# The token phase moved into the opening of the attention program, and maxima taken one turn ahead in seven of a turn's nine steps

## The chip, the core and the metric

The kernel runs on one core of a Trainium2 chip. The metric is the device time of one execution in microseconds (us). Inside the core, TensorE (PE) multiplies matrices into PSUM banks, VectorE (DVE), ScalarE (ACT) and GpSimd (POOL) work on tiles in SBUF and PSUM, and SyncE (SP) issues the DMA transfers. Each engine runs its own queue in order, and semaphores tie the queues together.

## What is computed

The input is x of 2 x 128 x 48 x 48, that is two batches of L = 2304 positions with 128 channels. First comes a convolution-like block with two S6 scans (one forward, one over the reversed sequence), then attention with 8 heads of width 128 over the 2304 tokens of a batch, then 8 experts of which two are chosen for each token. Cut to its core:

```python
x = x + Wp @ s6_forward_and_reverse(Wx @ group_norm(x) + bx) + bp
t = tokens(x)                                   # 2 x 2304 x 128
h = layer_norm(t)
A = softmax(q(h) @ k(h).T / sqrt(128))          # 8 heads, 2304 x 2304
t = t + concat_heads(A @ v(h)) @ w_out + b_out
t = t + top_2_of_8_experts(layer_norm(t))
```

## The kernel before

The program runs in phases: weights, stem, the scan of batch 0, then for each of the two batches a token phase and an attention phase, then the experts. The scan of batch 1 is spread over the attention turns of batch 0 (`scan=True`), so these turns carry more work than those of batch 1.

The **token phase** (`token_phase`) goes over the 18 tiles of 128 tokens in six groups of three. For a group PE sums the tokens from the two scan halves and the residual xres (t_ps), DVE adds the bias rows and takes the layer norm's statistics (L662 to L675), ACT takes the square root and writes the normalized tokens xh and their 16-bit part tok_hi (L707, L712), PE transposes xh, ACT and DVE split the transpose into xT_hi and xT_lo (L701, L687), and POOL writes tok_lo and adds the output bias to t. It has four PSUM banks for the sums and four for the transposes.

The **attention phase** (`attention_phase`) consists of NF = 48 turns T: eight heads times six blocks of W = 384 queries. A turn has KP = 9 steps kp, and a step two tiles of 128 keys. For a tile PE issues three matmuls of scores (L894 to L896: 16-bit high and low parts), one of maxima (L906) and, three steps later (LAG), three of the weighted sum (L919 to L921). ACT takes the exponentials from the scores twice, as p_hi and p (L1021, L1022); POOL writes p_lo, the difference (L1141).

The maxima of a turn are taken ahead of it, so that the exponentials get a shift. A maxima matmul has queries on partitions; DVE reduces each over 384 keys (`max_parts`, L1101). There are two banks for them, so that a maxima matmul waits for the reduction of the one two before it (semaphore max_part_ready). When all 18 of a turn are in, DVE takes the whole maximum (L1092) and writes its negative, max_neg (L1094); PE turns that into a row (`max_row`, L866) in the bank misc, and ACT puts the row into q_hi (take_row), for which the turn's first scores wait. Here, maxima of turn T + 2 (MLEAD = 2) run beside turn T, two in each step, and before turn 0 there are four turns without scores in which only the maxima of turns 0 and 1 and the first projections of queries run.

Other work of a turn, all of it through the one bank misc: `project` (L833, queries of four turns ahead, step 0; ACT takes q_hi, DVE q_lo), `sum_y` (L850, step 2, the scan's outputs of the turn before; DVE adds them in add_y, L1060), `max_row` (step 4), and `output` (L881, step 6; DVE scales and adds it in add_output, L1067 and L1071). In the last six turns of a batch add_output is followed by statistics for the next layer norm.

The scan of batch 1 puts eight steps into each turn: ACT makes the decay, DVE multiplies (`times_b`, L1035) and scans (`advance`, L1048), POOL multiplies the state by c (`times_c`, L1128). times_b and advance stand in steps 0 to 7 of DVE's order, times_c one step later ahead of p_lo. SP loads xres of batch 1 first, and then the pairs of scan rows.

The order on every engine is the order of the loops in the program; no scheduler changes it. On DVE a step is written as follows:

```python
for j in range(2):
    reduction of maxima 2*kp + j
    times_b if j == 0 else advance
q_lo (step 0) / add_y (step 2) / add_output (step 6)
```

Of the kernel before, what the change touches and what calls it, by code (L numbers as in the profile page):

```python
# [13 lines left out]
P = 128  # L14
# [23 lines left out]
MLEAD = 2  # L38
# [5 lines left out]
XR = 4  # L44
SCALE = float(P) ** -0.5
# [543 lines left out]
def token_phase(nc, m, s, b):  # L589

    t, u, ur, xres, ident = s["t"][:, b * NT:(b + 1) * NT, :], s["u"], s["ur"], s["xres"], s["ident"]
    tok_hi, tok_lo, xT_hi, xT_lo = s["tok_hi"], s["tok_lo"], s["xT_hi"], s["xT_lo"]
    tps = m.ps(f"t_ps_{b}", [P, 4, BANK])
    xps = m.ps(f"xh_ps_{b}", [P, 4, BANK])
    stats = m.sb(f"ln1_stats_{b}", [P, NT, 6])
    mv = m.sb(f"ln1_mv_{b}", [P, NT, 2])
    std = m.sb(f"ln1_std_{b}", [P, NT])  # L600
    rstd = m.sb(f"ln1_rstd_{b}", [P, NT])
    shift = m.sb(f"ln1_shift_{b}", [P, NT])
    eps = m.sb(f"ln1_eps_{b}", [P, 1])
    xh = m.sb(f"xh_{b}", [P, NT, P])
    const_in = m.sem(f"ln1_const_{b}")
    t_ps = m.sem(f"t_ps_ready_{b}")
    t_in = m.sem(f"t_ready_{b}")
    st = m.sem(f"ln1_stats_ready_{b}")
    mv_in = m.sem(f"ln1_mv_ready_{b}")
    std_in = m.sem(f"ln1_std_ready_{b}")  # L610
    rstd_in = m.sem(f"ln1_rstd_ready_{b}")
    shift_in = m.sem(f"ln1_shift_ready_{b}")
    xh_in = m.sem(f"xh_ready_{b}")
    hi_in = m.sem(f"tok_hi_ready_{b}")
    x_ps = m.sem(f"xT_ps_ready_{b}")
    xhi = m.sem(f"xT_hi_ready_{b}")
    xlo = m.sem(f"xT_lo_ready_{b}")
    NQ = NT // 3

    def row(lo):  # L620

        return s["rows"][:, lo:lo + P].rearrange("p (o c) -> p o c", o=1).broadcast_to([P, 3, P])

    def three(k):
        return slice(3 * k, 3 * k + 3)

    def bank(ps, k):
        return ps[:, k % 4, 0:3 * P].rearrange("p (r c) -> p r c", r=3)


    with nc.Block() as block:
        @block.tensor
        def _(pe):
            for k in range(NQ + 2):
                if k < NQ:
                    if k >= 4:
                        pe.wait_ge(t_in, k - 3)
                    for r in range(3):
                        o = bank(tps, k)[:, r, :]
                        at = slice((3 * k + r) * P, (3 * k + r + 1) * P)  # L640
                        nc.tensor.matmul(o, u[:, at], s["wpT"][:, 0, :], start=True, stop=False)
                        nc.tensor.matmul(o, ur[:, at], s["wpT"][:, 1, :], start=False, stop=False)
                        mm = nc.tensor.matmul(o, xres[:, at], ident[:], start=False, stop=True)
                    mm.then_inc(t_ps, 1)
                if k >= 2:
                    j = k - 2
                    pe.wait_ge(const_in, 2)
                    pe.wait_ge(xh_in, j + 1)
                    if j >= 4:
                        pe.wait_ge(xlo, j - 3)  # L650
                    for r in range(3):
                        mm = nc.tensor.transpose(bank(xps, j)[:, r, :], xh[:, 3 * j + r, :], ident[:])
                    mm.then_inc(x_ps, 1)

        @block.vector
        def _(v):
            nc.vector.memset(eps[:], 1e-5).then_inc(const_in, 1)
            nc.vector.memset(xh[:, :, 0], 1.0).then_inc(const_in, 1)
            for k in range(NQ + 3):
                if k < NQ:  # L660
                    v.wait_ge(t_ps, k + 1)
                    nc.vector.tensor_tensor(t[:, three(k), :], bank(tps, k), row(0), ALU.add).then_inc(t_in, 1)  # L662
                if 1 <= k <= NQ:
                    j = k - 1
                    v.wait_ge(std_in, j + 1)
                    nc.vector.reciprocal(rstd[:, three(j)], std[:, three(j)]).then_inc(rstd_in, 1)
                if k < NQ:
                    v.wait_ge(t_in, k + 1)
                    for i in range(3 * k, 3 * k + 3):
                        last = nc.vector.bn_stats(stats[:, i, :], t[:, i, :])  # L670
                    last.then_inc(st, 1)
                if 1 <= k <= NQ:

                    v.wait_ge(rstd_in, j + 1)
                    nc.vector.scalar_tensor_tensor(out=shift[:, three(j)], in0=mv[:, three(j), 0], scalar=-1.0,  # L675
                                                   in1=rstd[:, three(j)], op0=ALU.mult,
                                                   op1=ALU.mult).then_inc(shift_in, 1)
                if k < NQ:
                    v.wait_ge(st, k + 1)
                    for i in range(3 * k, 3 * k + 3):  # L680
                        last = nc.vector.bn_aggr(mv[:, i, :], stats[:, i, :])
                    last.then_inc(mv_in, 1)
                if k >= 3:
                    j = k - 3
                    v.wait_ge(xhi, j + 1)
                    cols = slice(3 * j * P, (3 * j + 3) * P)
                    nc.vector.tensor_tensor(xT_lo[:, cols], xps[:, j % 4, 0:3 * P],  # L687
                                            xT_hi[:, cols], ALU.subtract).then_inc(xlo, 1)

        @block.scalar  # L690
        def _(act):
            act.wait_ge(const_in, 1)
            for k in range(NQ + 3):
                if k < NQ:
                    act.wait_ge(mv_in, k + 1)
                    nc.scalar.activation(std[:, three(k)], mv[:, three(k), 1], ACT.Sqrt,
                                         bias=eps[:]).then_inc(std_in, 1)
                if k >= 3:
                    j = k - 3
                    act.wait_ge(x_ps, j + 1)  # L700
                    nc.scalar.copy(xT_hi[:, 3 * j * P:(3 * j + 3) * P],  # L701
                                   xps[:, j % 4, 0:3 * P]).then_inc(xhi, 1)
                if 1 <= k <= NQ:
                    j = k - 1
                    act.wait_ge(shift_in, j + 1)
                    for i in range(3 * j, 3 * j + 3):
                        last = nc.scalar.activation(xh[:, i, 1:P], t[:, i, 1:P], ACT.Identity,  # L707
                                                    scale=rstd[:, i:i + 1], bias=shift[:, i:i + 1])
                    last.then_inc(xh_in, 1)
# [15 lines left out]
def attention_phase(nc, m, s, b, scan, dram):  # L725
# [78 lines left out]
    with nc.Block() as block:  # L804
        if scan:
            @block.sync
            def _(sp):
                sp.dma_start(s["xres"][:], dram["xin"][:, 1, :]).then_inc(xres_in, 16)
                for k in range(NF * DT // 2):
                    c, n = divmod(2 * k, D2)  # L810
                    if k >= XR:
                        sp.wait_ge(dbx_in, 2 * (k - XR) + 2)
                        sp.wait_ge(da_in, 2 * (k - XR) + 2)
# [650 lines left out]
```

## Time and profile before

| | |
|---|---|
| median of 3 runs | 3056.12 us (3054.04 to 3057.48) |
| the profiled execution | 3056.88 us, its span 3055.10 us |
| busy in the span | PE 2786.6 us (91%), ACT 2382.8 (78%), DVE 2322.6 (76%), POOL 2268.2 (74%) |
| opening of batch 0 | 612.73 to 678.32 us: 65.59 us |
| turns of batch 0 | 678.32 to 1837.58 us: 1159.26 us |
| opening of batch 1 | 1837.58 to 1892.49 us: 54.91 us |
| turns of batch 1 | 1892.49 to 2937.90 us: 1045.41 us |

An opening is here the token phase and the four turns without scores. A profile shows one execution, on the engine's own clock, with what each instruction waited for. An instruction's time in the timeline includes its pipeline's filling, so that two instructions in a row on one engine can overlap; from one start to the next is what one of them costs its engine. The granted clock of PE is given as a share of 2.4 GHz, so 0.50 is 1.2 GHz.

### The profile page before, as it was taken

How to read it: one execution, taken by the hardware profiler on the slowest of the kernel's cores; microseconds unless marked ns; L12 is line 12 of the kernel's file. 1: busy time of each engine (PE TensorE's matmuls, PEld its weight loads, DVE VectorE, ACT ScalarE, POOL GpSimd, SP SyncE). 2: the span in 40 equal slices, each digit the busy share in tenths (PEclk: the TensorE clock that was granted, in tenths of full speed). 3: DMA queues.
4: the chain of work that ended last, by engine and by line, in shares of the span. 5: the costliest groups of instructions: out<-in, count | busy, mean ns of one | idle time of the engine just before them, and what ended most of it. 6: DMA issues, size and time to landing. Idle time of an engine off the chain costs nothing. (4 is left out here: it accounts for less than half of the span.)

```text
span 3055.1 us, 49886 instructions
## 1 busy us (share of the span) xinstructions
PE 2786.6 (91%) x16000; PEld 1530.4 (50%) x16000; DVE 2322.6 (76%) x4431; ACT 2382.8 (78%) x4982; POOL 2268.2 (74%) x1681
## 2 busy tenths in 40 slices
PE   4477777779999999999999997999999999999988
PEld 2122222335555555555555554666666666666653
DVE  6599999959999999999999975555555555555549
ACT  4345455448999999999999984999999999999940
POOL 1399999828999999999999992666666666666730
PEclk7799999979999999999999997999999999999989
DMA  2465666325555555555555530000000000000000
GB/s 80 128 170 157 163 158 161 117 68 125 135 135 131 130 135 133 132 131 134 132 132 132 135 94 1 1 1 1 1 1 1 1 1 1 1 1 1 1 1 31
DMA packets 67256, 244.06 MB, mean 80 GB/s; under 512 B 12337, under 2 KB 23601, under 8 KB 66482
## 3 DMA queue, kind: packets, MB, share of 16 engines
q1 hardware_dynamic: 66994, 240.87, 31.5%
q8 instruction: 127, 2.08, 0.3%
q14 instruction: 135, 1.11, 0.1%
HBM read 234.93 MB, written 5.90 MB: 79 GB/s over the span
## 5 line engine op out<-in xcount | busy, mean ns | idle before, releaser
L1141 POOL TENSOR_TENSOR p_lo<-p,p_hi 128x768 f16<-128x768 f32 x864 | 1419.4, 1643 | 480.0 <-ACT p L1022 476.8
L1101 DVE TENSOR_REDUCE max_parts<-max_ps 128x1 f32<-128x384 f32 x1728 | 946.1, 552 | 535.2 <-PE max_ps L906 508.1
L1021 ACT ACTIVATE p_hi<-s_ps,escale 128x384 f16<-128x384 f32 x1728 | 1007.2, 583 | 152.8 <-PE s_ps L896 89.7
L1022 ACT ACTIVATE p<-s_ps,escale 128x384 f32<-128x384 f32 x1728 | 1001.3, 579 | 0.0
L906 PE MATMUL max_ps<-xT_hi,q_hi 128*128 128x384 f16 x1728 | 574.6, 334 | 12.7 <-DVE max_parts L1101 12.7
L894 PE MATMUL s_ps<-q_hi,xT_hi 128*128 128x384 f16 x1728 | 566.1, 328 | 7.9 <-ACT p L1022 4.7
L919 PE MATMUL pv_ps<-p_hi,tok_hi 128*128 128x384 f16 x1728 | 564.0, 326 | 3.2 <-POOL p_lo L1141 0.7
L896 PE MATMUL s_ps<-q_hi,xT_lo 128*128 128x384 f16 x1728 | 563.7, 326 | 0.0
L895 PE MATMUL s_ps<-q_lo,xT_hi 128*128 128x384 f16 x1728 | 563.7, 326 | 0.0
L921 PE MATMUL pv_ps<-p_hi,tok_lo 128*128 128x384 f16 x1728 | 563.7, 326 | 0.0
L920 PE MATMUL pv_ps<-p_lo,tok_hi 128*128 128x384 f16 x1728 | 563.7, 326 | 0.0
L1128 POOL TENSOR_TENSOR ch<-h,xt 128x384 f32<-128x384 f32 x384 | 384.7, 1002 | 4.8 <-DVE h L1048 4.8
L583 POOL TENSOR_TENSOR ch<-h,c_sb 128x512 f32<-128x512 f32 (+1 forms) x320 | 362.0, 1162 | 6.4 <-DVE h L557 6.3
L1048 DVE TENSOR_TENSOR_SCAN h<-da,state,dbx 128x384 f32<-128x384 f32 x320 | 320.9, 1003 | 8.8 <-ACT da L971 7.4
L457 PE MATMUL delta_ps<-delta,pick 128*128 128x512 f32 (+1 forms) x640 | 291.6, 587 | 3.0 <-ACT da L516 2.5
L894 PEld LDWEIGHTS s_ps<-q_hi,xT_hi 128*128 128x128 f16 x1728 | 168.8, 98 | 174.1 <-ACT p L1022 80.6
L516 ACT ACTIVATE da<-delta_ps,aneg 128x512 f32<-128x512 f32 (+1 forms) x240 | 154.1, 644 | 125.0 <-PE delta_ps L457 113.7
L906 PEld LDWEIGHTS max_ps<-xT_hi,q_hi 128*128 128x128 f16 x1728 | 169.9, 98 | 152.2 <-DVE max_parts L1101 40.8
L971 ACT ACTIVATE da<-rows,aneg 128x384 f32<-128x384 f32 x384 | 238.5, 621 | 1.4 <-DMA rows<-rows_dram 1.4
L919 PEld LDWEIGHTS pv_ps<-p_hi,tok_hi 128*128 128x128 f16 x1728 | 169.0, 98 | 128.2 <-ACT z L1005 20.6
L896 PEld LDWEIGHTS s_ps<-q_hi,xT_lo 128*128 128x128 f16 x1728 | 169.2, 98 | 112.2 <-issue 0.5
L921 PEld LDWEIGHTS pv_ps<-p_hi,tok_lo 128*128 128x128 f16 x1728 | 169.1, 98 | 111.9 <-issue 0.2
(194 smaller groups left out, 3047.9 us busy)
## 6 DMA issues: line engine op xcount, KB each, us to landing
rows<-rows_dram SPq DMA_DIRECT2D x384, 384.0 KB, 5.1
dx_rows<-rows_dram SPq DMA_DIRECT2D x256, 256.0 KB, 4.2
dx_rows<-rows_dram SPq DMA_DIRECT2D x64, 128.0 KB, 2.9
xin<-in_xin SPq DMA_DIRECT2D x1, 2304.0 KB
xres<-in_xin SPq DMA_DIRECT2D x2, 1152.0 KB, 7.0
out<-out_sb SPq DMA_DIRECT2D x8, 256.0 KB, 2.0
wqkvT<-in_wqkvT SPq DMA_DIRECT2D x1, 1536.0 KB, 6.7
rows_dram<-delta SPq DMA_DIRECT2D x2, 576.0 KB, 5.6
```

Source lines behind the costliest of these rows:

```text
L894: nc.tensor.matmul(o, xT_hi[:, keys], q_hi[:, q, :], start=True, stop=False)
L895: nc.tensor.matmul(o, xT_hi[:, keys], q_lo[:, q, :], start=False, stop=False)
L896: nc.tensor.matmul(o, xT_lo[:, keys], q_hi[:, q, :], start=False, stop=True).then_inc(s_ready, 1)
L906: nc.tensor.matmul(mps[:, kt % 2, 0:W], q_hi[:, M % RING, i * P:(i + 1) * P], xT_hi[:, c * W:(c + 1) * W], start=True, stop=True).then_inc ...
L919: nc.tensor.matmul(o, tok_hi[:, kt, :], hi, start=kt == 0, stop=False)
L920: nc.tensor.matmul(o, tok_hi[:, kt, :], lo, start=False, stop=False)
L921: mm = nc.tensor.matmul(o, tok_lo[:, kt, :], hi, start=False, stop=kt == NT - 1)
L1021: nc.scalar.activation(p_hi[:, n % PR, j, :], src, ACT.Exp, scale=sc).then_inc(exp_hi, 1)
L1022: nc.scalar.activation(p32[:, n % PR, j, :], src, ACT.Exp, scale=sc).then_inc(exp_in, 1)
L1101: nc.vector.tensor_reduce(mxp[:, M % 2, i, c:c + 1], mps[:, j, 0:W], AX.X, ALU.max).then_inc(mx_part, 1)
L1128: nc.gpsimd.tensor_tensor(prod[:, n % HR, :], hh[:, n % HR, :], csb[:, c * W:(c + 1) * W], ALU.mult).then_inc(prod_in, 1)
L1141: nc.gpsimd.tensor_tensor(p_lo[:, n % PR], p32[:, n % PR], p_hi[:, n % PR], ALU.subtract).then_inc(lo_in, 1)
```

## The change

The function `token_phase` is gone. Its instructions stand in one loop of ten steps at the head of the attention program, together with the first four projections, the 18 maxima of turn 0 alone and, in batch 0, the rows of c for the scan (`rows_c`). Token sums use the two banks of the scores, the transposes two banks that the scan (b_ps, dbx) or the weighted sums use later. The four turns without scores are gone as well; the whole maximum and the row of turn 0 follow the loop.

In the turns, maxima run one turn ahead (MLEAD = 1). The table MPARTS says which of the 18 belong to a step: three in each of steps 0 to 3, two in each of steps 4 to 6, none in steps 7 and 8. whole_max stands at the head of step 7 on DVE, and max_row and take_row at the head of step 8. times_b and advance move from steps 0 to 7 to steps 1 to 8, and times_c behind p_lo on POOL. Several waits that order the use of misc change with this. The load of xres for batch 1 moves behind the first four pairs of rows on SP and waits for the six token sums. A maximum's number counts queries inside key blocks now, so that turn 0's can start when the first key block is there.

```diff
-MLEAD = 2
+MLEAD = 1
+MPARTS = (0, 3, 6, 9, 12, 14, 16, NT, NT, NT)
...
-            for T in range(-LEAD, NF + 1):
+            for k in range(NQ + 4):
+                if k < NQ:
+                    token_sum(k)
+                if 2 <= k < NQ + 2:
+                    turn_tokens(k - 2)
+                if k >= 4:
+                    if is_turn(k - 4) and k < LEAD + 4:
+                        project(k - 4 - LEAD)
+                    for M, c in OPEN[k - 4]:
+                        for i in range(TC):
+                            maxima(M, TC * c + i)
+                    if scan:
+                        rows_c(k - 4)
+            max_row(-1)
+            for T in range(NF + 1):
                 for kp in range(KP):
...
-                    if kp == 4 and is_turn(T + 1):
-                        max_row(T)
                     if kp == 6 and is_turn(T - 1):
                         output(T)
+                    if kp == KP - 1 and is_turn(T + 1):
+                        max_row(T)
                     for j in range(2):
                         if is_turn(T):
                             scores(T, 2 * kp + j)
-                        if is_turn(T + MLEAD):
-                            maxima(T + MLEAD, 2 * kp + j)
+                        if is_turn(T + MLEAD) and MPARTS[kp] + j < MPARTS[kp + 1]:
+                            maxima(T + MLEAD, MPARTS[kp] + j)
...
+                    if is_turn(T + MLEAD) and MPARTS[kp] + 2 < MPARTS[kp + 1]:
+                        maxima(T + MLEAD, MPARTS[kp] + 2)
                     if kp == LAG and is_turn(T):
                         weighted_sum(T, 0)
                         weighted_sum(T, 1)
...
+                    if kp == KP - 2 and is_turn(T + 1):
+                        whole_max(T + 1)
+                    for j in range(3):
+                        if is_turn(M) and MPARTS[kp] + j < MPARTS[kp + 1]:
+                            part_max(M, MPARTS[kp] + j)
+                        if scan and is_turn(T) and kp:
                             if j == 0:
-                                times_b(DT * T + kp)
-                            else:
-                                advance(DT * T + kp)
+                                times_b(DT * T + kp - 1)
+                            elif j == 1:
+                                advance(DT * T + kp - 1)
...
-                    if scan and kp:
-                        times_c(DT * T + kp - 1)
                     n = T * KP + kp
...
                     nc.gpsimd.tensor_tensor(p_lo[:, n % PR], p32[:, n % PR], p_hi[:, n % PR],
                                             ALU.subtract).then_inc(lo_in, 1)
+                    if scan and kp:
+                        times_c(DT * T + kp - 1)
```

PE's order around step 3 of a turn of batch 0 (s_ps are scores, max_ps maxima, pv_ps weighted sums; in brackets the semaphores waited for). Before, from the second tile's scores of step 2 on:

```order
L894 MATMUL s_ps<-q_hi,xT_hi 128x384 [waits exp_ready0]
L895 MATMUL s_ps<-q_lo,xT_hi 128x384
L896 MATMUL s_ps<-q_hi,xT_lo 128x384
L906 MATMUL max_ps<-xT_hi,q_hi 128x384 [waits max_part_ready0]
L919 MATMUL pv_ps<-p_hi,tok_hi 128x384
L920 MATMUL pv_ps<-p_lo,tok_hi 128x384
L921 MATMUL pv_ps<-p_hi,tok_lo 128x384
L894 MATMUL s_ps<-q_hi,xT_hi 128x384 [waits exp_ready0]
L895 MATMUL s_ps<-q_lo,xT_hi 128x384
L896 MATMUL s_ps<-q_hi,xT_lo 128x384
L906 MATMUL max_ps<-xT_hi,q_hi 128x384 [waits max_part_ready0]
```

And after, from the third maximum of step 2 on:

```order
L824 MATMUL max_ps<-xT_hi,q_hi 128x384 [waits max_part_ready0]
L810 MATMUL s_ps<-q_hi,xT_hi 128x384 [waits exp_ready0]
L811 MATMUL s_ps<-q_lo,xT_hi 128x384
L812 MATMUL s_ps<-q_hi,xT_lo 128x384
L824 MATMUL max_ps<-xT_hi,q_hi 128x384 [waits max_part_ready0]
L810 MATMUL s_ps<-q_hi,xT_hi 128x384 [waits exp_ready0]
L811 MATMUL s_ps<-q_lo,xT_hi 128x384
L812 MATMUL s_ps<-q_hi,xT_lo 128x384
L824 MATMUL max_ps<-xT_hi,q_hi 128x384 [waits max_part_ready0] x2
L843 MATMUL pv_ps<-p_hi,tok_hi 128x384 [waits p_lo_ready0,z_ready0]
```

Before, step 3's two maxima each follow a tile's scores; after, the last two of four maxima stand in a row, and the weighted sums of the new turn behind them.

DVE's order at the end of a turn of batch 0, from add_output in step 6 on (misc_ps is the output, dbx and h belong to the scan, max_neg is the negative of the whole maximum). Before:

```order
L1067 RECIPROCAL sum_inv<-misc_ps 128x3 [waits out_ps_ready0]
L1071 SCALAR_TENSOR_TENSOR t<-misc_ps,sum_inv,t 128x128 [waits sum_inv_ready0]
L1071 SCALAR_TENSOR_TENSOR t<-misc_ps,sum_inv,t 128x128 x2
L1101 TENSOR_REDUCE max_parts<-max_ps 128x1 [waits max_ps_ready0]
L1035 TENSOR_TENSOR dbx<-b_ps,rows 128x384 [waits scanned1,b1_ps_ready,rows1_landed3]
L1101 TENSOR_REDUCE max_parts<-max_ps 128x1 [waits max_ps_ready0]
L1048 SCALAR_TENSOR_TENSOR h<-da,state,dbx 128x384 [waits state1_saved,prod1_ready,da1_ready,dbx1_ready]
L1101 TENSOR_REDUCE max_parts<-max_ps 128x1 [waits max_ps_ready0] x2
L1092 TENSOR_REDUCE maximum<-max_parts 128x3 [waits max_part_ready0]
L1094 TENSOR_SCALAR max_neg<-maximum 128x3 [waits max_ready0]
```

And after:

```order
L1086 TENSOR_REDUCE max_parts<-max_ps 128x1 [waits max_ps_ready0]
L1041 SCALAR_TENSOR_TENSOR h<-da,state,dbx 128x384 [waits state1_saved,prod1_ready,da1_ready,dbx1_ready]
L1062 RECIPROCAL sum_inv<-misc_ps 128x3 [waits out_ps_ready0]
L1066 SCALAR_TENSOR_TENSOR t<-misc_ps,sum_inv,t 128x128 [waits sum_inv_ready0]
L1066 SCALAR_TENSOR_TENSOR t<-misc_ps,sum_inv,t 128x128 x2
L1092 TENSOR_REDUCE maximum<-max_parts 128x3 [waits max_part_ready0]
L1094 TENSOR_SCALAR max_neg<-maximum 128x3 [waits max_ready0]
L1028 TENSOR_TENSOR dbx<-b_ps,rows 128x384 [waits scanned1,b1_ps_ready,rows1_landed3]
```

The whole maximum and max_neg stood between two turns, a whole turn ahead of the scores that use them; they follow add_output at once now, for the turn that begins two steps later.

## Rows read from the trace of the kernel before

**Rows 1.** Stretches: start:end, length, each engine's busy time, PE's clock, DMA share, GB/s.
```profile
core 0: us, PE busy (x) PEld busy (x) DVE busy (x) ACT busy (x) POOL busy (x), PEclk, DMA share, GB/s
612.73:678.32 65.59, 47.28 (x195) 26.25 (x196) 35.01 (x107) 22.82 (x51) 11.22 (x12) 0.68 0.27 66
678.32:1837.58 1159.26, 1141.93 (x7361) 649.09 (x7360) 1068.10 (x2008) 1086.81 (x2335) 1069.27 (x816) 1.00 0.53 129
1837.58:1892.49 54.91, 39.61 (x181) 22.01 (x182) 34.78 (x106) 17.69 (x42) 11.20 (x12) 0.67 0.00 1
1892.49:2937.90 1045.41, 1041.55 (x6571) 638.75 (x6569) 543.84 (x1188) 949.24 (x1868) 709.08 (x432) 1.00 0.00 1
```

**Rows 2.** Timeline of PE, one turn of batch 0: start, length, line, operation.
```profile
1590.17 0.33 PE L833 MATMUL misc_ps<-xT_hi,m_hi 128*128 128x384 f16 x1
...
1595.30 1.50 PE L850 MATMUL misc_ps<-ch,ysel 128*32 128x384 f32 x16
1596.73 0.34 PE L894 MATMUL s_ps<-q_hi,xT_hi 128*128 128x384 f16 x1
...
1597.23 0.33 PE L906 MATMUL max_ps<-xT_hi,q_hi 128*128 128x384 f16 x1
...
1597.88 0.33 PE L894 MATMUL s_ps<-q_hi,xT_hi 128*128 128x384 f16 x1
...
1601.53 0.33 PE L866 MATMUL misc_ps<-ident,max_neg 128*128 128x128 f16 x3
...
1606.47 0.83 PE L881 MATMUL misc_ps<-vo,z 128*128 128x129 f32 x6
1607.14 0.33 PE L894 MATMUL s_ps<-q_hi,xT_hi 128*128 128x384 f16 x1
...
1613.96 0.33 PE L833 MATMUL misc_ps<-xT_hi,m_hi 128*128 128x384 f16 x1
```

**Rows 3.** Timeline of DVE in the same turn; in brackets its idle time before.
```profile
1597.59 0.56 DVE L1101 TENSOR_REDUCE max_parts<-max_ps 128x1 f32<-128x384 f32 x1 [0.70 <-PE max_ps L906]
...
1599.20 1.00 DVE L1048 TENSOR_TENSOR_SCAN h<-da,state,dbx 128x384 f32<-128x384 f32 x1
1600.12 0.53 DVE L1060 TENSOR_TENSOR u<-misc_ps,u 128x384 f32<-128x384 f32 x1
1600.57 0.55 DVE L1101 TENSOR_REDUCE max_parts<-max_ps 128x1 f32<-128x384 f32 x1
1601.04 0.56 DVE L1035 TENSOR_TENSOR dbx<-b_ps,rows 128x384 f32<-128x384 f32 x1
...
1610.52 0.15 DVE L1067 RECIPROCAL sum_inv<-misc_ps 128x3 f32<-128x3 f32 x1
...
1611.49 0.55 DVE L1101 TENSOR_REDUCE max_parts<-max_ps 128x1 f32<-128x384 f32 x1
...
1614.84 0.17 DVE L1092 TENSOR_REDUCE maximum<-max_parts 128x3 f32<-128x18 f32 x1
1615.04 0.39 DVE L1094 TENSOR_SCALAR max_neg<-maximum 128x3 f16<-128x3 f32 x1
```

**Rows 4.** Timeline of POOL in the same turn.
```profile
1599.69 1.65 POOL L1141 TENSOR_TENSOR p_lo<-p,p_hi 128x768 f16<-128x768 f32 x1 [0.89 <-ACT p L1022]
...
1614.41 1.00 POOL L1128 TENSOR_TENSOR ch<-h,xt 128x384 f32<-128x384 f32 x1
```

**Rows 5.** Timeline of POOL and DVE, another turn of batch 0 and one of batch 1.
```profile
1736.22 1.64 POOL L1141 TENSOR_TENSOR p_lo<-p,p_hi 128x768 f16<-128x768 f32 x1
...
1736.34 1.55 DVE L1094 TENSOR_SCALAR max_neg<-maximum 128x3 f16<-128x3 f32 x1
...
2852.26 0.17 DVE L1094 TENSOR_SCALAR max_neg<-maximum 128x3 f16<-128x3 f32 x1
```

**Rows 6.** Timeline of DVE and ACT in the token phase of batch 0.
```profile
631.77 0.56 DVE L662 TENSOR_TENSOR t<-t_ps,rows 128x384 f32<-128x384 f32 x1
...
632.36 0.68 DVE L670 BATCH_NORM_STATS2 ln_stats<-t 128x6 f32<-128x128 f32 x3
...
635.50 0.51 ACT L712 CAST tok_hi<-xh 128x384 f16<-128x384 f32 x1
```

More of the change, by code:

```diff
@@ L44 @@
 XR = 4
+NQ = NT // TC
+OPEN = [[(m, c) for m in range(MLEAD) for c in range(NC) if max(m, c) == j] for j in range(NC)]
 SCALE = float(P) ** -0.5
@@ L586, in _ @@
                     own_times_b(n + 6)
[L589 to L709, printed above, removed]
-                    act.wait_ge(const_in, 2)
-                    act.wait_ge(xh_in, j + 1)
-                    nc.scalar.copy(tok_hi[:, three(j), :], xh[:, three(j), :]).then_inc(hi_in, 1)
-        @block.gpsimd
-        def _(pool):
-            for k in range(NQ):
-                pool.wait_ge(xh_in, k + 1)
-                nc.gpsimd.tensor_tensor(t[:, three(k), :], t[:, three(k), :], row(P), ALU.add)
-                pool.wait_ge(hi_in, k + 1)
-                nc.gpsimd.tensor_tensor(tok_lo[:, three(k), :], xh[:, three(k), :], tok_hi[:, three(k), :],
-                                        ALU.subtract)
@@ L725, in attention_phase, with opening_place @@
+def opening_place(turn, c):
+    return TC * [x for part in OPEN for x in part].index((turn, c))
 def attention_phase(nc, m, s, b, scan, dram):
@@ L793, in attention_phase, with row, three, place @@
         ur_in = m.sem("y1_turned")
+        xh = prod[:, 0:NC, :].rearrange("p c w -> p (c w)").rearrange("p (n e) -> p n e", n=NT)
+        xbanks = [bps, dbx]
+    else:
+        xh = m.sb(f"xh{b}", [P, NT, P])
+        xbanks = [pvps[:, 0], pvps[:, 1]]
+    def row(lo):
+        return s["rows"][:, lo:lo + P].rearrange("p (o c) -> p o c", o=1).broadcast_to([P, TC, P])
+    def three(k):
+        return slice(TC * k, TC * k + TC)
+    def place(M, kt):
+        if M < MLEAD:
+            return opening_place(M, kt // TC) + kt % TC
+        return M * NT + kt
     def cols(T):
@@ L840, in sum_y @@
                     pe.wait_ge(ql_in, T + 2 + LEAD)
+                elif T + 1 < NF:
+                    pe.wait_ge(row_in, T + 2)
                 else:
@@ L914, in weighted_sum @@
                     pe.wait_ge(z_in, F - PV + 1)
+                if kt == 0 and F == 0:
+                    pe.wait_ge(tok_in, 2 * NQ)
+                    if scan:
+                        pe.wait_ge(c_in, NC)
+                if kt == 0 and F < PV:
+                    pe.wait_ge(xlo, NQ)
                 if j == 0:
@@ L1129, in times_c @@
                                         ALU.mult).then_inc(prod_in, 1)
+            for k in range(NQ):
+                pool.wait_ge(xh_in, k + 1)
+                nc.gpsimd.tensor_tensor(tk[:, three(k), :], tk[:, three(k), :], row(P), ALU.add).then_inc(tok_in, 1)
+                pool.wait_ge(hi_in, k + 1)
+                nc.gpsimd.tensor_tensor(tok_lo[:, three(k), :], xh[:, three(k), :], tok_hi[:, three(k), :],
+                                        ALU.subtract).then_inc(tok_in, 1)
+            pool.wait_ge(tok_in, 2 * NQ)
             if scan:
```

221 lines of the change are left out of this document (165 added, 56 removed).

## The prediction

> **What bounds the kernel now.** I read the split by stretches first [rows 1]. The two stretches of attention turns hold 2204.67 of the 3055.10 us; in them TensorE (PE) is busy 98.5% and 99.6% of the time at a granted clock of 1.00, so PE sets their pace. VectorE (DVE) follows in batch 0 with 1068.10 of 1159.26 us (92%), since it also scans for batch 1; in batch 1 it has 52%. The openings, 65.59 and 54.91 us, run at a clock of 0.68 and 0.67 with every engine waiting for another.
>
> Then one turn of batch 0 on PE [rows 2]. It lasts 23.79 us (project at 1590.17 to the next at 1613.96). From the scores at 1607.14 to 1613.96, PE starts 42 matmuls, one every 0.1625 us; sum_y takes 1.43 to the next score, output 0.67. What PE must issue: 18 tiles x 7 matmuls and 3 of project are 129 x 0.1625 = 20.96, max_row about another 0.16, so 23.22 us. Waits of all kinds are 0.57 us a turn: any new one is paid nearly whole.
>
> Then DVE in the same turn [rows 3]: a reduction starts 0.36 after its maxima matmul (1597.23, 1597.59) and frees the bank 0.56 after its start. From start to the next start, reduction costs 0.47, scan 0.92, add_y 0.45, add_output 0.97, the whole maximum's reduce 0.20; times_b, 0.56 long, I put at 0.46 like its neighbours.
>
> **What the change does to a turn of batch 0.** The number of maxima stays 18 a turn; their places change, from two in each of nine steps to 3,3,3,3,2,2,2,0,0. There are two banks for them, so a maxima matmul needs the reduction of the one two before it.
>
> *Step 3.* Clock at 0 where step 2's first score starts, after sum_y. By the new order PE reaches maxima 7, 8, 9, 10, 11 of the turn at 1.63, 2.28, 2.92, 3.57, 3.74: each three scores and each three weighted sums between them take 0.49. No weighted sums lie between the last four, because step 3 puts its own behind them. DVE starts reduction 7 at 1.63 + 0.36 = 1.99, the scan at 2.46, reduction 8 at 3.38, add_y at 3.85, reduction 9 at 4.30; its bank is free at 4.86. Maximum 11 wants that bank at 3.74, so PE stands still **1.10 us**. Behind the waiting matmul stand step 3's weighted sums and all the rest of PE's queue. Ends: 0.5 if add_y and scan overlap better than their pitches say, 1.3 with hand-over latencies. I take 1.10, as every term has its own row.
>
> *Step 8.* Before, max_neg was done some 9.9 us ahead of its max_row (1615.04 + 0.39, a turn earlier, is 1591.64; max_row is at 1601.53) [rows 2, 3]. Now whole_max stands at the head of step 7, behind step 6's scan and add_output, and max_row at the head of step 8. Clock at 0 where step 6's second score starts: last maximum at 0.49, its reduction 0.85, scan 1.32, add_output 2.24, reduce 3.21, max_neg asked for at 3.41. PE has 19 matmuls to issue until max_row: 3.09. So PE waits even if max_neg runs at once: at the 0.17 us of batch 1 [rows 5] that ends at 3.58, plus the hand-over.
>
> But max_neg does not run at will. At 1736.34 one took 1.55 us: it ended at 1737.89, and GpSimd's (POOL's) p_lo that began just before it at 1736.22 ended at 1737.86 [rows 5]. In the ordinary turn it takes 0.39 and ends with times_c (1614.41 + 1.00 = 1615.41, against 1615.43) [rows 3, 4]. So max_neg waits for the POOL instruction under way. The Trainium skill says so too ("SBUF — State Buffer", section "SBUF: two separate sides"): of the two, whichever starts first holds the shared port pair for its whole instruction; the row of 1.55 us agrees. p_lo starts 1.81 after the second score of its step (1597.88, 1599.69) and takes 1.65, times_c 1.00. Here then p_lo of step 6 runs from 1.81 to 3.46, with times_c right behind it to about 4.4, in after's order. max_neg, asked for at 3.41, is caught inside p_lo. Three outcomes: granted between p_lo and times_c, done 3.48, PE waits **0.39**; granted behind times_c, done 4.44, **1.35**; only when POOL runs dry, behind p_lo of step 7 at about 6.05, **2.96**. In the rows it ended at times_c's end in one case and at p_lo's in the other; p_lo follows times_c in the old order as times_c follows p_lo in the new, and the ask falls at the very end of p_lo. I take 1.35, the middle one, as nearest to the ordinary turn [rows 3, 4], and keep both ends.
>
> *Given back.* Waits of before, 0 to 0.57 a turn; with maxima gone from steps 7 and 8 DVE catches up there. I take 0.40.
>
> *Other moves cost nothing:* times_b and advance go one step later with POOL's times_c behind p_lo; POOL's sum a turn is 9 x 1.65 + 8 x 1.00 = 22.85, under the new turn; were the turn 23.2, it would leave 0.4 and begin to show. The wait of project on the row of maxima hides behind the two tiles of step 8. The xres load behind the first row pairs stands ahead of pairs that are needed a turn later.
>
> Sum per turn: 1.10 + 1.35 - 0.40 = +2.05 us (0.50 + 0.39 - 0.57 = +0.3 at least, 1.30 + 2.96 = +4.3 at most). Turns 1 to 42 have all of it: **+86 us** (13 to 180; without the double extremes 39 to 155). In turns 43 to 46 the layer norm's statistics stand ahead of whole_max as well, 0.68 for three [rows 6] and about 0.4 for the aggregation: 3 us a turn, **+12**.
>
> **Batch 1** has no scan, add_y or times_c. At step 3 DVE only has its four reductions in a row, 4 x 0.47 against PE's 4 x 0.16 + 2 x 0.49: a stall of 0.11 to 0.16. At step 8: reduction 0.85, add_output 1.32, reduce 2.29, max_neg asked for at 2.49, inside p_lo (1.81 to 3.46): done at 3.48, +0.39. Free, it would be ready in time: 0. So 0.5 x 42 = **+21** (5 to 21), and the four turns with statistics +6: **+27** (11 to 27).
>
> **The openings.** Before, the token phase takes about half, and four turns of maxima alone follow, 36 of them at a slowed clock. After, ten steps carry tokens and 18 maxima together, with two banks for token sums where four were. The start and steps 0 to 3 stay as they were, 19.0 us (612.73 to the add of step 4 at 631.77). From a step's add to its tok_hi the chain takes 3.73 us (631.77, 635.50) [rows 6]; in steps 4 and 5 it also carries take_q and q_lo, about 0.5 each with xT_lo, and three reductions, 1.4: about 6.6 each. Steps 6 and 7 I put at 5.0 and 4.0, the last two at 1.73, whole_max, max_row, take_row and the first project at 2.5. That makes 47.2, with hand-overs 47.8, for batch 1 (-7). The six rows_c and their copies, put at 1.3 each, make 55.7 for batch 0 (-10). The four turns of maxima before ran at a low clock; with all of the opening at 1.00 it would be about -31 together, and with 6.6 for each of steps 4 to 7 about -12. I take **-17**, the sum of my step times.
>
> **Sum**, against the profiled execution's 3056.88 us (span 3055.10 and 1.78 around it; the median of the runs, 3056.12, is 0.8 lower): 3056.9 + 86 + 12 + 27 - 17 = **3165 us**.
>
> **The rivals.**
> - *Early grant*: max_neg gets in between p_lo and times_c. For it: at 1736.34 it ran at p_lo's end at once. 0.96 us less in 42 turns, 40 us: 3125.
> - *Starved*: POOL takes its next instruction first each time until it runs dry; 1.61 more in 42 turns, 68 us: 3233. For it: POOL has 1069 of 1159 us in this stretch; against it: two rows in which the grant came at the first boundary.
> - *Faster*: DVE keeps up. If the reductions of steps 2 and 3 are through when PE wants the banks (it decides at under 0.1 us of stall) and max_neg arrives by 3.09, the turns keep 23.4 (-0.40 x 42 = -17) and the openings give -17: 3023. A sentence of the Trainium skill speaks for it ("Perfetto Trace Analysis", section "Optimization Strategy"): regimes with different busy engines may gain from being interleaved; the openings, at a clock of 0.67 [rows 1], are such a pair. Against: DVE's sum of starts in step 2 and 3 is longer than PE's.
> - *Cancelled*: only 0.4 us a turn of stall is left, and openings pay for it: about 3056.
> - *Clock falls*: PE would be busy 23.2 of 25.8 us (90%), between the turns' 98.5% at 1.00 and the opening's 72% (47.28 of 65.59) at 0.68. If it came to 0.9 in batch 0, another 2.6 x 42 = 109: 3274.
>
> **How the numbers follow.** Forecast 3165 (alone 3140 to 3190): 0.46. Early grant 0.25, starved 0.12, clock 0.05, faster 0.08, cancelled 0.04. The range leaves out faster, cancelled and clock (0.17): from early grant with a shorter stall at step 3 (3125 less 0.7 a turn, 29, = 3096, put at 3095) to starved, 3233, put at 3235. About 0.2% (6 us) is what a measurement of this kernel can tell from no change. Faster 0.08, same 0.04, slower 0.88.
>
> **What would show it.** In the new profile: batch 0's turn at 25.8, batch 1's at 22.3; idle time of PE ahead of the maxima matmul, released by max_parts, near 1.1 us once a turn; ahead of max_row, released by max_neg, near 1.35; max_neg longer than 0.39 us, ending with times_c; openings near 56 and 48 us. Wrong if PE shows no wait at those two places, or if the openings do not shorten.

## The result, and the profile after

The changed kernel takes 3156.88 us (median of 4 runs, 3153.87 to 3158.61) where the kernel before takes 3055.08 us beside it: a ratio of 1.0329 with a 95% interval of 1.0316 to 1.0342, 3.3% slower. The forecast was 3165 us. The profiled execution has a span of 3156.3 us, 101.2 more than before.

The same split by stretches as in [rows 1], now with the boundaries of the changed kernel (first token sum to first scores, scores to the next token sum, and so on; the columns are those of [rows 1]):

```profile
614.99:667.28 52.29, 35.38 (x176) 25.70 (x177) 25.67 (x87) 21.63 (x49) 11.18 (x12) 0.78 0.33 83
667.28:1911.79 1244.51, 1149.72 (x7379) 659.25 (x7378) 1097.47 (x2028) 1110.85 (x2338) 1071.68 (x816) 1.00 0.49 120
1911.79:1960.35 48.56, 30.95 (x163) 23.75 (x164) 25.68 (x87) 17.59 (x42) 11.18 (x12) 0.71 0.00 1
1960.35:3040.64 1080.29, 1059.15 (x6589) 640.16 (x6587) 579.00 (x1206) 947.69 (x1868) 709.31 (x432) 1.00 0.00 1
```

Against [rows 1]: the opening of batch 0 is 13.3 us shorter (65.59 to 52.29), the turns of batch 0 are 85.3 longer (1159.26 to 1244.51), the opening of batch 1 is 6.35 shorter (54.91 to 48.56), and the turns of batch 1 are 34.9 longer (1045.41 to 1080.29). The first stretch begins 2.26 later (614.99 against 612.73) and what follows the last is 1.5 shorter; the diff touches neither, and runs differ by as much. PE's busy time in the turns of batch 0 has grown by 7.8 of the 85.3 us (1141.93 to 1149.72, with a clock of 1.00), so the new time there is waiting. In batch 1 it has grown by 17.6 of the 34.9 us (1041.55 to 1059.15): the 18 maxima that stood in the opening before make some 3 us of it, and the modelled end of each matmul ahead of a wait counts as busy too, so that the view understates short waits.

What PE waited for in the turns of batch 0 (the view of waits, 680 to 1900 us: total us, times, longest):

```profile
PE misc_ps L778 <- DVE max_neg L1094: 48.9, 47, 2.9
PE max_ps L824 <- DVE max_parts L1086: 37.6, 92, 0.6
```

Two places, 92 and 47 waits in 48 turns: two at step 3 and one at max_row in almost every turn. In the kernel before, max_row waits nowhere in these turns. One turn on PE (timeline; in brackets idle time ahead of the instruction and who ended it), to be laid beside [rows 2]:

```profile
1644.98 1.50 PE L764 MATMUL misc_ps<-ch,ysel 128*32 128x384 f32 x16
...
1650.49 0.34 PE L824 MATMUL max_ps<-xT_hi,q_hi 128*128 128x384 f16 x1 [0.33 <-DVE max_parts L1086]
...
1651.41 0.34 PE L824 MATMUL max_ps<-xT_hi,q_hi 128*128 128x384 f16 x1 [0.59 <-DVE max_parts L1086]
...
1657.11 0.83 PE L795 MATMUL misc_ps<-vo,z 128*128 128x129 f32 x6
...
1663.50 0.33 PE L778 MATMUL misc_ps<-ident,max_neg 128*128 128x128 f16 x3 [1.33 <-DVE max_neg L1094]
...
1665.62 0.33 PE L745 MATMUL misc_ps<-xT_hi,m_hi 128*128 128x384 f16 x1
```

The idle time shown begins where the modelled end of the matmul before lies, 0.17 us behind the place where the next could have started; so the last one costs the turn 1.33 + 0.17 = 1.50. The first two matmuls that wait are maxima 10 and 11 of the turn, the pair of step 3, with 0.92 of shown idle. By the same reckoning that pair costs the turn 1.26: the matmul ahead of it starts at 1649.83, and without waits maximum 11 would have started two pitches of 0.1625 later, at 1650.16 and not at 1651.41.

The turns have two lengths, 25.15 us (25.03 in the first ones) and 26.00, in no order; turns with a new scan block are 0.65 to 0.85 longer (0.65 in the kernel before). Which of the two it is goes with max_neg. The timeline of DVE and POOL around one that is long and one that is short:

```profile
1660.73 1.65 POOL L1193 TENSOR_TENSOR p_lo<-p,p_hi 128x768 f16<-128x768 f32 x1
1662.33 1.00 POOL L1175 TENSOR_TENSOR ch<-h,xt 128x384 f32<-128x384 f32 x1
1662.33 1.02 DVE L1094 TENSOR_SCALAR max_neg<-maximum 128x3 f16<-128x3 f32 x1
...
1686.74 1.65 POOL L1193 TENSOR_TENSOR p_lo<-p,p_hi 128x768 f16<-128x768 f32 x1
1688.33 0.17 DVE L1094 TENSOR_SCALAR max_neg<-maximum 128x3 f16<-128x3 f32 x1
1688.35 1.02 POOL L1175 TENSOR_TENSOR ch<-h,xt 128x384 f32<-128x384 f32 x1
```

In both, max_neg starts 1.6 us behind p_lo and within 0.02 us of times_c. Once it ends with times_c, 1.02 later; once it is through in 0.17. Of 43 max_neg from 712 to 1793 us, 23 took about 0.2, 19 about 1.02, and one of the last turns 1.58. Not all of them are ties: 12 of the 23 short ones start 0.06 to 0.14 ahead of times_c (seven of the first turns, and five with a new scan block). In the other 30 the two start within 0.02 us of each other, and there 11 are short and 19 long.

In batch 1 no times_c runs; a turn there takes 22.51 us instead of 21.82:

```profile
2494.78 1.64 POOL L1193 TENSOR_TENSOR p_lo<-p,p_hi 128x768 f16<-128x768 f32 x1 [1.30 <-ACT p L1015]
2495.47 0.97 DVE L1094 TENSOR_SCALAR max_neg<-maximum 128x3 f16<-128x3 f32 x1
2496.59 0.33 PE L778 MATMUL misc_ps<-ident,max_neg 128*128 128x128 f16 x3 [0.38 <-DVE max_neg L1094]
```

max_neg asks in the middle of p_lo, ends with it (2496.44 and 2496.42), and PE's row starts 0.15 later.

### The profile page after: what moved, and what is told of

Same layout as the page of the kernel before. It is cut to its first block and busy times, and to the rows that moved or that the text cites. A ratio compares the mean times of both kernels' runs of the same rounds, so it can differ in the third digit from the quotient of the medians.

```text
span 3156.3 us, 49913 instructions
## 1 busy us (share of the span) xinstructions
PE 2794.1 (89%) x16000; PEld 1542.9 (49%) x16000; DVE 2368.8 (75%) x4431; ACT 2403.7 (76%) x4982; POOL 2271.0 (72%) x1681
## 5 line engine op out<-in xcount | busy, mean ns | idle before, releaser
L824 PE MATMUL max_ps<-xT_hi,q_hi 128*128 128x384 f16 x1728 | 566.3, 329 | 62.9 <-DVE max_parts L1086 55.8
```

What stands on the lines that cost most here:

```text
L824: nc.tensor.matmul(mps[:, n % 2, 0:W], q_hi[:, M % RING, i * P:(i + 1) * P], xT_hi[:, c * W:(c + 1) * W], start=True, stop=True).then_inc( ...
```

## The experiments

All are edits of the changed kernel unless said otherwise. Theory: two waits of PE make the whole loss, one at step 3 for the two banks of maxima, one at step 8 for max_neg, which in its turn waits for POOL. Rivals: DVE simply has too much to do in a turn; it is the chain of DVE and not POOL that makes max_neg late; the loss comes with the new opening.

**Three maxima in other steps.** Step 3 gets two again, the third ones go to steps 4 and 5.

```diff
-MPARTS = (0, 3, 6, 9, 12, 14, 16, NT, NT, NT)
+MPARTS = (0, 3, 6, 8, 10, 13, 16, NT, NT, NT)
```

> The changed kernel with one line changed: the table of maxima per step is 3,3,2,2,3,3,2,0,0 instead of 3,3,3,3,2,2,2,0,0, so that step 3, where no weighted sums lie between the maxima, has two again. Theory (the two banks of maxima run out at step 3): the wait of PE there goes, a turn of batch 0 is 0.9 us shorter (24.3 and 25.1 instead of 25.15 and 26.00), one of batch 1 0.1 to 0.2 shorter (22.4); in all 3157 - 46 x 0.9 - 46 x 0.15 = about 3109. Rival (VectorE has too much work in steps 1 to 6 altogether): the wait only moves to steps 4 and 5, the turns keep their lengths, 3145 to 3157.

Measured: 3133.97 us, ratio 1.0257 (1.0241 to 1.0272). The wait for max_parts is gone from the turns of batch 0; what is left in the view of waits is max_row, and it has grown. The waits of batch 0, and one max_neg with times_c:

```profile
PE misc_ps L778 <- DVE max_neg L1094: 65.6, 47, 3.8
```

```profile
957.91 0.99 POOL L1175 TENSOR_TENSOR ch<-h,xt 128x384 f32<-128x384 f32 x1
957.97 0.96 DVE L1094 TENSOR_SCALAR max_neg<-maximum 128x3 f16<-128x3 f32 x1
```

The wait did not move to steps 4 and 5: the theory holds against the rival there. A long turn went from 26.00 to 25.25 us, a short one from 25.03 to 24.23, one of batch 1 from 22.51 to 22.36: 0.75 to 0.80 and 0.15 for step 3. But the total fell by 23 us and not by 48, since max_neg now asks 0.06 us behind times_c in 35 turns, and only the first seven are short. What step 3 gave, the other wait took back in the 16 turns that had been short and are long now.

**No max_neg.** The reduction writes 16 bits into max_neg's tile, and ACT changes the sign.

```diff
-                nc.vector.tensor_reduce(mx_sb[:, R % 2, :], mxp[:, R % 2], AX.X, ALU.max).then_inc(mx_in, 1)
-                v.wait_ge(mx_in, R + 1)
-                nc.vector.tensor_scalar(mneg[:, R % 2, :, 0], mx_sb[:, R % 2, :], -1.0, None,
-                                        ALU.mult).then_inc(mneg_in, 1)
+                nc.vector.tensor_reduce(mneg[:, R % 2, :, 0], mxp[:, R % 2], AX.X, ALU.max).then_inc(mneg_in, 1)
...
-                nc.scalar.copy(q_hi[0:1, R % RING, :], misc[0:1, 0:W]).then_inc(row_in, 1)
+                nc.scalar.activation(q_hi[0:1, R % RING, :], misc[0:1, 0:W], ACT.Copy, scale=-1.0).then_inc(row_in, 1)
```

> The changed kernel without max_neg: the whole maximum's reduction writes its 16-bit result where max_neg wrote, and ScalarE changes the sign when it takes the row. Theory (max_neg waits for GpSimd, the reduction ahead of it does not): in batch 0 the turns of 26.00 go, all take about 25.0; in batch 1 the reduction is through before PE comes to max_row, so that its turns fall from 22.51 to about 21.95. In all 3157 - 22 x 0.85 - 46 x 0.2 - 46 x 0.55 = about 3104. Rival (the work of VectorE ahead of whole_max, add_output above all, is what is late, whoever holds GpSimd): batch 1 keeps 22.4, batch 0 keeps two lengths of turn, 3140 to 3157.

Measured: 3097.27 us, ratio 1.0136 (1.0121 to 1.0151). The waits of batch 0, and the reduction beside p_lo:

```profile
PE max_ps L824 <- DVE max_parts L1086: 37.6, 92, 0.6
PE misc_ps L778 <- DVE max_neg L1092: 17.0, 46, 1.3
```

```profile
956.19 1.64 POOL L1190 TENSOR_TENSOR p_lo<-p,p_hi 128x768 f16<-128x768 f32 x1
957.60 0.17 DVE L1092 TENSOR_REDUCE max_neg<-max_parts 128x3 f16<-128x18 f32 x1
```

The reduction starts and ends while p_lo runs and takes 0.17 us: it does not wait for POOL. All turns of batch 0 take 24.83 to 24.96 us (the ones with a new scan block 25.60), those of batch 1 21.97. The long turns are gone, and batch 1 has lost its wait at max_row, as the theory said; step 3 is untouched at 37.6 us. In batch 1 the reduction stands in the middle of p_lo (at 2159.29, with p_lo from 2158.79 for 1.64) and takes 0.17 too. What is left at max_row, 0.28 shown, is the chain of DVE in front: the rival's share, 17 us of 49. The edit also takes one instruction out of that chain: a short turn lost 0.20 by it (25.15 to 24.95), a long one 1.05.

The Trainium skill ("SBUF — State Buffer", section "SBUF: two separate sides") says that a DVE operation in a two-port mode, or with two inputs in SBUF, and a GpSimd operation exclude each other for a whole instruction. The two runs fit that, with 1.02 us for a max_neg that asked with times_c and 0.17 for the reduction inside p_lo; which mode either of them runs in, no run shows.

**max_neg a little later.** A memset of one column stands between reduction and max_neg.

```diff
                 v.wait_ge(mx_in, R + 1)
+                nc.vector.memset(idle[:], 0.0)
                 nc.vector.tensor_scalar(mneg[:, R % 2, :, 0], mx_sb[:, R % 2, :], -1.0, None,
```

> The changed kernel with one tiny instruction (a memset of one column) between the whole maximum's reduction and max_neg, which comes about 0.06 us later. Theory (whoever asks first when p_lo ends gets in, and max_neg and times_c ask at the same moment): now times_c is always first, each turn of batch 0 pays about 1.35 at max_row, the turns of 25.15 become about 26.05; batch 1, where p_lo covers it anyway, stays at 22.51; in all 3157 + 22 x 0.87 + 24 x 0.03 = about 3177. Rival (the two lengths of turn come from something else than this tie): the mix stays, 3157 to 3161.

Measured: 3160.45 us, ratio 1.0340 (1.0325 to 1.0356). The edit did not do what it was meant for. The timeline of DVE:

```profile
1196.75 0.16 DVE L1093 TENSOR_REDUCE maximum<-max_parts 128x3 f32<-128x18 f32 x1
1196.95 0.17 DVE L1096 TENSOR_SCALAR max_neg<-maximum 128x3 f16<-128x3 f32 x1
1196.98 0.06 DVE L1095 MEMSET idle<- 128x1 f32 x1
```

max_neg still starts 0.20 behind the reduction, as in [rows 3] (1614.84, 1615.04). So the run says nothing on the tie but that it is still one: 17 of 43 short, 25 long, one of 1.58.

**max_neg later, for certain.** Two more reductions whose results nobody reads stand ahead of the real one.

```diff
+                nc.vector.tensor_reduce(idle[:, 0], mxp[:, R % 2], AX.X, ALU.max)
+                nc.vector.tensor_reduce(idle[:, 1], mxp[:, R % 2], AX.X, ALU.max)
                 nc.vector.tensor_reduce(mx_sb[:, R % 2, :], mxp[:, R % 2], AX.X, ALU.max).then_inc(mx_in, 1)
```

> The changed kernel with two more reductions of the same size, whose results nobody reads, ahead of the whole maximum's reduction: max_neg asks about 0.4 us later, well behind the start of times_c. Theory (max_neg and times_c ask at the same moment, and who is second waits for the other's whole instruction): max_neg is second in every turn of batch 0, all take 25.85 to 26.1; batch 1, where p_lo still covers it, stays at 22.51. In all 3157 + 22 x 0.85 = about 3176. Rival (the two lengths of turn have another cause): both lengths stay, or all turns get 0.4 longer, batch 1's too: 3157 + 92 x 0.4 = 3194.

Measured: 3180.94 us, ratio 1.0402 (1.0385 to 1.0419). POOL and DVE in one turn:

```profile
1203.92 0.16 DVE L1093 TENSOR_REDUCE idle<-max_parts 128x3 f32<-128x18 f32 x1
1203.99 0.16 DVE L1094 TENSOR_REDUCE idle<-max_parts 128x3 f32<-128x18 f32 x1
1204.07 0.16 DVE L1095 TENSOR_REDUCE maximum<-max_parts 128x3 f32<-128x18 f32 x1
1204.11 0.99 POOL L1178 TENSOR_TENSOR ch<-h,xt 128x384 f32<-128x384 f32 x1
1204.27 0.87 DVE L1097 TENSOR_SCALAR max_neg<-maximum 128x3 f16<-128x3 f32 x1
```

The two cost only 0.07 us each, but that is enough: max_neg asks 0.01 to 0.16 behind the start of times_c, and 42 of 43 wait for that one; the last, with statistics ahead of it, is behind p_lo. Ordinary turns take 25.93 to 26.10 us, none is short; batch 1 stays at 22.51.

**max_neg earlier.** The scan of step 6 goes behind whole_max on DVE.

```diff
                     if kp == KP - 2 and is_turn(T + 1):
                         whole_max(T + 1)
+                    if scan and is_turn(T) and kp == KP - 2:
+                        advance(DT * T + kp - 2)
...
-                            elif j == 1:
+                            elif j == 1 and kp != KP - 3:
                                 advance(DT * T + kp - 1)
```

> The changed kernel with one scan in each turn of batch 0 moved: VectorE does step 6's advance behind whole_max instead of ahead of add_output, so that max_neg asks 0.92 us earlier, in the middle of p_lo, and times_c, which needs that scan, cannot start at p_lo's end. Theory (the same tie, from the other side): max_neg gets in at p_lo's end in every turn, the turns of 26.00 become 25.15 or a little less; batch 1 has no scan and stays at 22.51. In all 3157 - 22 x 0.85 = about 3138. Rival (the later times_c makes the next p_lo and so the weighted sums late): turns over 25.5, 3155 or more.

Measured: 3144.20 us, ratio 1.0281 (1.0266 to 1.0296). POOL and DVE in one turn:

```profile
1191.21 1.64 POOL L1195 TENSOR_TENSOR p_lo<-p,p_hi 128x768 f16<-128x768 f32 x1
1191.90 0.97 DVE L1094 TENSOR_SCALAR max_neg<-maximum 128x3 f16<-128x3 f32 x1
1193.87 1.00 POOL L1177 TENSOR_TENSOR ch<-h,xt 128x384 f32<-128x384 f32 x1 [1.02 <-DVE h L1041]
```

max_neg asks in the middle of p_lo and ends with it in the ordinary turns (1192.87 against 1192.85). Turns take 25.24 to 25.36 us: short ones, 0.2 longer than in the changed kernel. times_c now waits 1.02 for its scan; that this is what makes them longer is not shown. Batch 1 is as it was. Together with the run before this one, the two lengths are the tie: in these turns, whoever of max_neg and times_c asks first as p_lo ends goes first.

**The new opening with the old turns.** Turns as in the kernel before, two turns ahead with all their waits; the opening then holds 36 maxima.

```diff
-MLEAD = 1
-MPARTS = (0, 3, 6, 9, 12, 14, 16, NT, NT, NT)
+MLEAD = 2
+MPARTS = (0, 2, 4, 6, 8, 10, 12, 14, 16, NT)
...
+                    if kp == 4 and is_turn(T + 1):
+                        max_row(T)
                     if kp == 6 and is_turn(T - 1):
                         output(T)
-                    if kp == KP - 1 and is_turn(T + 1):
-                        max_row(T)
...
-                    if kp == KP - 2 and is_turn(T + 1):
+                    if kp == 0 and is_turn(T + 1):
                         whole_max(T + 1)
```

> The opening of the changed kernel with the turns of the kernel before: maxima two turns ahead, two in each step, max_row in step 4, whole_max between the turns, times_b, advance and times_c where they were. The opening then has 36 maxima instead of 18. Theory (all of the loss is in the turns, and the opening gains by overlap): turns of 23.80 and 21.82 us again; 18 more reductions at 0.47 add 5 to 9 us to openings of 52.3 and 48.6, so 57 to 61 and 54 to 57 against 65.6 and 54.9 before; in all 3045 to 3054. Rival 1 (the new opening gains only because it has half the maxima): openings as before or longer, 3055 to 3065. Rival 2 (the loss in the turns comes with the new opening's waits or banks): turns over 24.5, above 3080.

Measured: 3054.90 us against 3057.16, ratio 0.9995 (0.9985 to 1.0004): no difference. The turns take 23.80 and 21.82 us, those of the kernel before, so the loss does not come with the opening. The two openings by stretches:

```profile
610.85:674.09 63.24, 43.09 (x194) 28.61 (x195) 35.40 (x107) 21.44 (x49) 11.20 (x12) 0.78 0.29 69
1832.72:1889.33 56.61, 37.89 (x181) 23.76 (x182) 35.54 (x107) 17.50 (x42) 11.20 (x12) 0.69 0.00 1
```

They sum to 119.85 us, against 65.59 + 54.91 = 120.50 before [rows 1] and 52.29 + 48.56 = 100.85 in the changed kernel. So the merging of token phase and maxima by itself gave 0.6 us, which one profile of each cannot tell from nothing (in the other runs that keep the changed kernel's opening, the two sum to 98 to 101 us), and 19.0 came from the 18 maxima that an opening needs no longer when they are taken one turn ahead: the first rival of this run, nearly whole. The forecast for it, that overlap would hide half of the second 18, was wrong.

**Both waits taken away, max_row one tile later.** The spread table and the missing max_neg of above, and

```diff
-                    if kp == KP - 1 and is_turn(T + 1):
-                        max_row(T)
                     for j in range(2):
+                        if j and kp == KP - 1 and is_turn(T + 1):
+                            max_row(T)
                         if is_turn(T):
                             scores(T, 2 * kp + j)
...
-                    if kp == KP - 1 and is_turn(T + 1):
-                        take_row(T + 1)
...
                         for j in range(2):
+                            if j and kp == KP - 1 and is_turn(T + 1):
+                                take_row(T + 1)
                             src = sps[:, j, 0:W]
```

> The changed kernel with three edits: maxima 3,3,2,2,3,3,2,0,0 per step; max_neg gone (the reduction writes 16 bits, ScalarE changes the sign with the row); and max_row and take_row between the two tiles of step 8, one tile (0.98 us) later. Theory (the two waits, at step 3 and at max_row, are the whole loss of a turn): from 24.95 us without max_neg, 0.75 less for step 3 and 0.45 less for what is left at max_row, 23.75; batch 1 21.82 again. In all 3097 - 46 x 1.2 - 46 x 0.15 = about 3035, faster than the kernel before by what the openings gave, 20. Rival (the row now comes too late for the next turn's project and scores): 0.2 to 0.5 us a turn more, 3050 to 3075.

Measured: 3067.29 us against 3057.23, ratio 1.0035 (1.0022 to 1.0048). The rival came true. Both old waits are gone, but a third has taken their place. ACT's timeline at the end of a turn, and PE's at the next project:

```profile
1595.27 0.61 ACT L1014 ACTIVATE p_hi<-s_ps,escale 128x384 f16<-128x384 f32 x1
1595.73 0.61 ACT L1015 ACTIVATE p<-s_ps,escale 128x384 f32<-128x384 f32 x1
1596.19 0.46 ACT L958 ACTIVATE q_hi<-misc_ps 1x384 f16<-1x384 f32 x1
```

```profile
1596.71 0.34 PE L745 MATMUL misc_ps<-xT_hi,m_hi 128*128 128x384 f16 x1 [0.41 <-ACT q_hi L958]
```

take_row stands behind two exponentials, and project, which needs the bank, waits 0.41 shown, 0.58 with the overlap: turns of 24.51 us.

**max_row half a tile earlier.** As before, but max_row behind the first tile's scores of step 8 and take_row ahead of its exponentials.

```diff
                     for j in range(2):
                         if is_turn(T):
                             scores(T, 2 * kp + j)
+                        if j == 0 and kp == KP - 1 and is_turn(T + 1):
+                            max_row(T)
```

> As the kernel with all three edits (spread maxima, no max_neg, a later max_row), but max_row stands behind the scores of step 8's first tile, half a tile earlier, and take_row ahead of that tile's exponentials again, so that ScalarE takes the row 0.9 us earlier than there. Theory (there the row was queued on ScalarE behind the exponentials of the first tile, and project waited 0.41 us for it, 0.58 with the matmul's overlap): project no longer waits, and the reduction's result is there 3.54 us after step 6's second score, before max_row at 3.58; turns of batch 0 24.51 - 0.58 = 23.93, of batch 1 21.82. In all 3067 - 46 x 0.58 - 46 x 0.04 = about 3039, 0.6% faster than the kernel before. Rival (the row cannot be early enough at either end: PE waits for the reduction again, or ScalarE's exponentials come later and the scores' banks with them): turns of 24.3 or more, 3057 or more.

Measured: 3050.54 us (6 runs) against 3060.36 (10 runs), ratio 0.9967 (0.9955 to 0.9979): 0.33% faster than the kernel before; by the two ratios (1.0329 / 0.9967) the changed kernel takes 3.6% longer. Neither project nor max_row waits in an ordinary turn:

```profile
1581.04 0.33 PE L778 MATMUL misc_ps<-ident,max_neg 128*128 128x128 f16 x3
1582.67 0.33 PE L745 MATMUL misc_ps<-xT_hi,m_hi 128*128 128x384 f16 x1
...
1605.14 0.33 PE L778 MATMUL misc_ps<-ident,max_neg 128*128 128x128 f16 x3
1606.77 0.33 PE L745 MATMUL misc_ps<-xT_hi,m_hi 128*128 128x384 f16 x1
```

Turns take 23.92 to 24.10 us here and 21.82 in batch 1. The expectation was 0.6%; 0.17 us a turn, some 8 us, are missing from it, in gaps too small for the view of waits, whose cause stays open. The openings sum to 97.9 us, 22.6 less than before, and the turns of batch 0 take 1170.3, 11.0 more: about half of what the openings gain is left over once the two waits are gone. The other moves of the change (times_b and advance one step later, times_c behind p_lo, whole_max at the end of the turn) are all still in this kernel, whose ordinary turns are only 0.1 to 0.3 us above 23.80, so that little room is left for a cost of theirs.

## Why the prediction was right, and where it was wrong

The time, 3156.88 against 3165, the sign and the two places were right; the sum came out because two errors in it, some -20 us (the short turns) and +13 (the hand-over), nearly cancelled, and that is luck.

- **Step 3.** Forecast: 1.10 less 0.40 that comes back elsewhere, 0.70 a turn. Measured by taking it away: 0.75 to 0.80; the stall itself is 1.26 in the turn shown above. The wait is where it was put. The prediction let only maximum 11 wait; by its own times maximum 10 waits too, since it wants at 3.57 the bank that reduction 8 frees at 3.38 + 0.56 = 3.94, which does not change the sum. In batch 1, 0.15 against a forecast of 0.11 to 0.16.
- **Step 8.** The order of grants was the step that failed. Of the three outcomes the prediction took one for all turns, the grant behind times_c; the runs show that it goes one way and the other, 23 short and 19 long. "Early grant" and the forecast were no alternatives, but each held in about half of the turns. The request came where it was forecast, 3.41 after step 6's second score (1658.92 and 1662.33 in the turn shown). What was off is the end of p_lo: the prediction put it at 1.81 + 1.65 = 3.46, by p_lo's length, but times_c starts 1.60 behind p_lo's start (1660.73, 1662.33), so at 3.41 as well. That is the tie.
- **Starved.** A max_neg that waited in the ordinary turns got in at the first end of a POOL instruction, in the changed kernel and with two more reductions ahead of it, though p_lo stood right behind times_c. But the rival's mechanism does occur: in three of the profiles one max_neg at the start of batch 0's turns is passed over, and one of the three is the trace of the kernel before, where the prediction's rows left it out:

```profile
699.20 1.65 POOL L1141 TENSOR_TENSOR p_lo<-p,p_hi 128x768 f16<-128x768 f32 x1
699.91 5.13 DVE L1094 TENSOR_SCALAR max_neg<-maximum 128x3 f16<-128x3 f32 x1
700.80 1.01 POOL L1128 TENSOR_TENSOR ch<-h,xt 128x384 f32<-128x384 f32 x1
701.76 3.26 POOL L1141 TENSOR_TENSOR p_lo<-p,p_hi 128x768 f16<-128x768 f32 x2
```

  It asked inside p_lo and ended at 705.04, with the last of three more POOL instructions (701.76 + 3.26 = 705.02). One of 4.11 us, at 679.58, stands in the run with the spread maxima, and one of 5.13, at 695.86, in the run with the old turns. Why these were passed over and the later ones were not stays open. Of the two rows that the prediction set against this rival, only the ordinary turn speaks: behind the p_lo of 1736.22 the next POOL instruction starts at 1738.25, so nothing of POOL's asked when max_neg got in at 1737.86, and that row says nothing for "early grant" either.
- **The hand-over.** From max_neg's end to the first matmul of max_row 0.15 us pass (2496.44, 2496.59). The step "done 4.44, 1.35" left that out, as did batch 1's 0.39. With it a long turn is 0.70 + 1.35 + 0.15 = 2.20 above 23.80, and 26.00 was measured; one of batch 1 is 0.39 + 0.15 + 0.15 = 0.69 above 21.82, and 22.51 was measured.
- **Sums.** Batch 0: +85 against 86 + 12; the 23 turns that were short took 0.85 less each, some 20, and the hand-over put 43 x 0.15, some 6, back. Batch 1: +34.9 against 27, of which the hand-over is 46 x 0.15 = 7. In the last turns the statistics made max_row wait 2.9 where 3 was said.
- **Openings.** -19.7 against -17, batch 1 -6.35 against -7, batch 0 -13.3 against -10. The size was near, but the step that explained it by times of the merged chain did not tell where the gain comes from: with the old number of maxima the merged opening gains 0.6.
- **Faster, cancelled, clock.** The granted clock stayed at 1.00 in the turns of both batches, with PE busy 92% of those of batch 0 (1149.72 of 1244.51). The Trainium skill ("Perfetto Trace Analysis", section "Optimization Strategy") says that interleaving stretches with different busy engines may help; in this opening it gave 0.6 us, no more than the scatter.

## What to carry to other kernels

Where an engine has no slack, look at each moved step for what stands right behind the wait it brings: a buffer pair was enough for two or three a step with weighted sums between them, and too little for four with only scores between them, though the total is the same. A tiny instruction can cost more than a microsecond when it shares something with a long one on another engine, and when both ask at once the profile before cannot say who wins: compare starts and not ends, look at every case in the trace and not at two, price each outcome, weight them, and look whether it can be written as an operation that does not share. Take a wait away on the chip and look at what is late next before the gain is counted, since the second wait took back part of what the first one gave and a third stood behind both.

## What the runs showed of the hardware

- A TENSOR_SCALAR of 128x3 (32 bits in, 16 out) took 0.17 us free and up to 1.58 beside one GpSimd TENSOR_TENSOR in the turns counted above; at the start of batch 0's turns in the kernel before one took 5.13, passed over at the ends of three GpSimd instructions. A TENSOR_REDUCE from 128x18 to the same 16-bit tile took 0.17 with GpSimd in the middle of its instruction.
- Of two requests within 0.02 us of each other, at the end of the instruction that held them off, VectorE won 11 times and GpSimd 19 in one execution; with max_neg 0.01 to 0.16 us behind, times_c won 42 times of 42, and with max_neg 0.06 to 0.14 ahead, max_neg won 12 of 12.
- Small reductions in a row start 0.07 us apart (0.16 long each); an instruction that waits for the one before it by a semaphore starts 0.20 behind it, and a memset between the two hides in that.
